# Other dense steps for filling a scratch table, and rows loaded whole at the start of the second expert pass

**Profiler page.** One profiled execution on the slowest core, in us unless ns is written; L12 is line 12 of the kernel. 1 busy time (PEld: TensorE's weight loads), 2 busy tenths in 40 slices (PEclk: granted clock), 3 DMA queues, 4 the chain that ended last, 5 costly groups with the idle time before them and its releaser, 6 DMA issues.

```text
span 831.4 us, 20806 instructions
## 1 busy us (share of the span) xinstructions
PE 743.6 (89%) x5453; PEld 654.7 (79%) x5458; DVE 671.1 (81%) x2291; ACT 587.0 (71%) x1683; POOL 578.8 (70%) x774
## 2 busy tenths in 40 slices
PE   8999999999999999999999987987885789998860
PEld 5887888888788888888885787987784689998750
DVE  5999999999999999999998788867873456765540
ACT  5997999998899999899984465645652456765530
POOL 6586677777677767766666377777776467777776
PEclk9999999999999999999999999989998999999995
DMA  7897799999999889433311799999985999999622
GB/s 227 169 254 227 208 278 279 298 296 287 286 302 296 273 270 279 122 103 97 96 59 60 237 310 323 313 318 313 313 290 211 267 389 404 405 398 330 206 102 101
DMA packets 132879, 207.76 MB, mean 250 GB/s; under 512 B 34975, under 2 KB 67231, under 8 KB 132791
## 3 DMA queue, kind: packets, MB, share of 16 engines
q1 hardware_dynamic: 103719, 123.43, 45.9%
q0 software_dynamic: 28784, 83.02, 32.6%
q10 hardware_dynamic: 288, 0.27, 0.1%
HBM read 93.14 MB, written 109.33 MB: 244 GB/s over the span
## 4 chain that ended last, share of the span: by engine, by line
PE 34%; DVE 24%; issue 13%; POOL 11%; DMA 11%; ACT 4%; SPq 3%; DVEq 0%; POOLq 0%; ACTq 0%
POOL out_rows L728 7%; PE ps_q L807 5%; DVE y L1287 4%; DMA we<-row_in 3%; DVE scaled L1274 3%; DVE st L1177 3%; DMA bins<-row_in,put_at 3%; DMA row_in<-bins 3%; PE ps_att L775 2%; PE ps_mg L829 2%; DVE att L1254 2%; DVE kv L1260 2%; PE ps_q L928 2%; PE ps_q L929 2%; PE ps_q L930 2%
## 5 line engine op out<-in xcount | busy, mean ns | idle before, releaser
L700 POOL DMA_INDIRECT bins<-rows x128 | 129.2, 1009 | 69.9 <-POOL rows L691 47.9
L728 POOL DMA_INDIRECT out_rows<-y,put_at x135 | 130.8, 969 | 57.3 <-issue 37.0
L728 POOL DMA_INDIRECT bins<-row_in,put_at x135 | 130.9, 970 | 53.5 <-issue 45.3
L807 PE MATMUL ps_q<-h_t,wq 128*128 128x256 f32 x512 | 131.9, 380 | 2.2 <-ACT h_t L1055 2.2
L807 PEld LDWEIGHTS ps_q<-h_t,wq 128*128 128x128 f32 x512 | 91.7, 189 | 16.3 <-ACT h_t L1055 3.9
L1177 DVE BATCH_NORM_STATS2 st<-y 128x6 f32<-128x512 f32 x128 | 89.6, 701 | 6.4 <-DMA y<-in_x 4.2
L928 PE MATMUL ps_q<-we_head,row_head 128*128 x288 | 87.9, 305 | 5.9 <-DVE row_rest L1467 5.9
L587 POOL TENSOR_TENSOR c_rest<-c_sb,c_head 128x240 fp32r<-128x240 f32 x64 | 47.6, 743 | 59.0 <-DVE y L1287 55.8
L675 POOL TENSOR_TENSOR y<-y,beta_sb 128x512 f32<-128x512 f32 x64 | 85.0, 1328 | 0.8 <-DVE y L1287 0.8
L1125 ACT ACTIVATE ps_q<-ps_q,row_in 128x256 f32<-128x256 f32 x128 | 51.9, 444 | 43.4 <-PE ps_q L930 42.8
L930 PE MATMUL ps_q<-we,row_head 128*128 x288 | 81.5, 283 | 0.0
(11 more groups left out here) (216 smaller groups left out, 2327.4 us busy)
## 6 DMA issues: line engine op xcount, KB each, us to landing
bins<-zeros SPq DMA_DIRECT2D x35, 1024.0 KB, 4.7
row_in<-bins SPq DMA_DIRECT2D x120, 260.0 KB
row_in<-bins SPq DMA_DIRECT2D x150, 132.0 KB, 2.0
y<-in_x SPq DMA_DIRECT2D x64, 256.0 KB
c_sb<-in_ctx_t SPq DMA_DIRECT2D x64, 120.0 KB, 2.7
we<-in_we_t SPq DMA_DIRECT2D x8, 512.0 KB, 5.2
we<-be_dram POOLq DMA_DIRECT2D x8, 512.0 KB, 8.8
we<-row_in POOLq DMA_DIRECT2D x8, 512.0 KB, 7.3
```

Of the source, the lines that this page charges most:

```text
L700: pool.indirect_dma_start(out=bins[0], in_=r[:, t, :], out_offset=bass.IndirectOffsetOnAxis(ap=r[:, t, POS_COL:POS_COL + 1].bitcast(I32), ...
L728: pool.indirect_dma_start(out=bins[1] if k == 0 else out, in_=row_in[:, t, :] if k == 0 else y[:, t, :], out_offset=bass.IndirectOffsetOnA ...
L807: mm = pe.matmul(ps_q[dc][:, 0:S], wq[:, c, dc * P:(dc + 1) * P], h_t[:, c, :, :], start=(c == 0), stop=(c == KC - 1))
```

**Old kernel.**

- median of 3 runs (lowest to highest): 834.35 us (833.31 to 835.29)
- the profiled execution, its span: 833.14 us, 831.4 us
- PE busy, PEld: 743.6 us (89%), 654.7 us
- DVE, ACT, POOL busy: 671.1 us (81%), 587.0 us, 578.8 us
- dense stage, first pass, second pass, roughly: 0 to 460 us, 460 to 632 us, 643 to 832 us
- bytes moved by DMA: 207.76 MB, mean 250 GB/s
- row load of 132 KB, of 128 KB, issue to landing: 2.0 us, 3.1 us
- piece of 1,024 KB for `bins1`, issue to landing: 4.7 us

**Task.**

```python
x = x + xattn(ctx_1024, layernorm(x), Wq, bq, Wk, bk, Wv, bv, gamma, beta)
t = layernorm(x)
weights = softmax(t @ gate_w.T)
top2_w, top2_idx = top_k(weights, 2)
y = relu(einsum('nh,edh->ned', t, expert_w) + expert_b)
out = sum(take(y, top2_idx) * top2_w)
x = x + out
```

**Modification.** The pieces of `bins1` are filled in the last 34 of those steps from 12 to 62 in which neither `add_bias` nor `subtract_heads` is issued: 16, 17, 20, 22, 25, 26, 28, 29, 32, 34, 36 to 38, 40 to 42, 44 to 46 and 48 to 62. Steps 60 to 62 load no batch. And every row tile of the second pass is loaded whole, with one transfer of 260 KB.

```diff
--- before.py
+++ after.py
@@ -64,7 +64,9 @@
 SUM_STEP = SLABS + 2
 FIRST_FOLD, FOLD_STEPS = SUM_STEP + 2, 3
 FIRST_HEAD = FIRST_FOLD + FOLD_STEPS
-SPLIT_PAIRS, PART_LAG = 8, 2
+BIAS_STEPS = [FIRST_FOLD + FOLD_STEPS * g for g in range(GROUPS)]
+REST_STEPS = [FIRST_HEAD + 2 * GROUP * (g + 1) for g in range(GROUPS)]
+FILL_STEPS = [s for s in range(LEAD, NB - 1) if s not in BIAS_STEPS + REST_STEPS][-FILLS:]
 RB = 4
 LOG_EXP_SET = 6
 
@@ -405,7 +407,6 @@
         s_py = sem("pair_multiplied")
         s_y = sem("pair_result_ready")
         s_loc = sem("second_position_step")
-        s_part = [sem(f"partial_sums_loaded{n}") for n in range(SPLIT_PAIRS)]
         s_sum2 = sem("pair_rows_summed")
         s_put = [sem(f"pair_rows_put{n}") for n in range(PAIRS)]
 
@@ -495,8 +496,8 @@
                     load(nxt)
                 if s.c < LEAD:
                     prepare_experts(s.c)
-                if LEAD <= s.c < LEAD + FILLS:
-                    fill_second(s.c - LEAD)
+                if s.c in FILL_STEPS:
+                    fill_second(FILL_STEPS.index(s.c))
 
             dense_steps(step, 0, NB)
 
@@ -533,26 +534,15 @@
             def load_second(k, i):
                 firsts = rows_of(k, i)
 
-                def load_part(j, low, high, landed):
-                    for t in range(2 * j, 2 * j + (1 if mixed_pair(i, j) else 2)):
-                        first = first_trip(i) and t == 0 and landed is s_in[0]
-                        sp.dma_start(row_in[:, t, low:high], bins[k][bass.ds(firsts[t], P), low:high]
-                                     ).then_inc(s_in0 if first else landed, 16)
-
                 if first_trip(i):
                     for j in range(PAIRS):
                         sp.wait_ge(s_put[j], put_count(1, 0, j))
-                    for j in range(SPLIT_PAIRS + PART_LAG):
-                        if j < SPLIT_PAIRS:
-                            load_part(j, D, FULL, s_in[j])
-                        if j >= PART_LAG:
-                            load_part(j - PART_LAG, 0, D, s_part[j - PART_LAG])
-                    for j in range(SPLIT_PAIRS, PAIRS):
-                        load_part(j, 0, FULL, s_in[j])
-                else:
-                    for j in range(PAIRS):
+                for j in range(PAIRS):
+                    if not first_trip(i):
                         sp.wait_ge(s_sum2, pair_number(k, i, j) - PAIRS + 1)
-                        load_part(j, 0, FULL, s_in[j])
+                    for t in range(2 * j, 2 * j + (1 if mixed_pair(i, j) else 2)):
+                        landed = s_in0 if first_trip(i) and t == 0 else s_in[j]
+                        sp.dma_start(row_in[:, t, 0:FULL], bins[k][bass.ds(firsts[t], P), :]).then_inc(landed, 16)
 
             expert_bodies(sp, load_first, 0, peel_first=1, peel_last=1)
             expert_bodies(sp, load_second, 1, peel_first=1, peel_last=1)
@@ -704,12 +694,10 @@
                             in_offset=None).then_inc(s_row[f.buf(4)], 16)
                 if 0 <= s.c < SLABS - 1:
                     add_slab(s.c + 1)
-                g, n = divmod(s.c - FIRST_FOLD, FOLD_STEPS)
-                if 0 <= g < GROUPS and n == 0:
-                    add_bias(g)
-                for g in range(GROUPS):
-                    if s.c == FIRST_HEAD + 2 * GROUP * (g + 1):
-                        subtract_heads(g)
+                if s.c in BIAS_STEPS:
+                    add_bias(BIAS_STEPS.index(s.c))
+                if s.c in REST_STEPS:
+                    subtract_heads(REST_STEPS.index(s.c))
 
             dense_steps(step, 0, NB + 3)
             pool.wait_ge(s_prefill, 2 * 16 * FILLS)
@@ -1526,8 +1514,6 @@
                     sum_tile(j, 0, ps_y[j % YB])
                     at = sum_tile(j, 1, ps_y[j % YB])
                 else:
-                    if isinstance(number, int) and number < TRIPS * PAIRS + SPLIT_PAIRS:
-                        dve.wait_ge(s_part[j], 32)
                     if not (isinstance(number, int) and number < (TRIPS + 1) * PAIRS):
                         dve.wait_ge(s_put[j % PAIRS], put_count(k, i, j))
                     out_of = ps_y[j % YB]
@@ -1552,7 +1538,8 @@
                 if k == 0:
                     locate(slice(0, 2), 0, s_loc0, 0)
                 else:
-                    dve.wait_ge(s_part[0], 32)
+                    dve.wait_ge(s_in0, 16 * (k + 1))
+                    dve.wait_ge(s_in[0], rows_loaded(k, 0, 0))
                     place_pair(0)
                 dve.wait_ge(s_y0, k + 1)
                 sum_one(0).then_inc(s_sum0, 1)
```

**After the run.** Faster: a run takes 0.75% less time than it did.

| | kernel before | kernel after |
|---|---|---|
| median (lowest to highest), 9 runs each | 834.35 us (832.04 to 835.44) | 828.14 us (826.79 to 832.08) |
| ratio, 95% interval | | 0.9925 (0.9908 to 0.9942) |
| span of the profiled execution | 831.4 us | 827.0 us |

The change makes the kernel 6.2 us faster; 828.4 us was forecast.

What follows compares the result with a forecast made beforehand. The prediction took TensorE and the DMA engines, both full in the second pass, to carry the gain at its start to the end; 834.35 - 2.5 - 3.5 = about 828.4 us, range 823.5 to 833.0.

Steps and rivals of the forecast that it cites:

- 2.5 us for the fills: Dense stage, about 120 to 300 us: moving fills out of steps with a weight transfer gains 2.5 us.
- 3.5 us for the loads: Start of the second pass: loading the first eight pairs as whole rows gains 3.5 us net.
- the size of the halves: Start of second pass: 132 and 128 KB halves move 257 and 286 GB/s, against 404 with whole rows.
- 4.5 of TensorE's 6.4 us of waits: Second pass, 652 to 680 us: of 6.4 us TensorE loses, mostly waiting for rows, 4.5 us come back.
- The charge: Start of second pass: 260 KB must land before the first transposes, costing about 0.5 us for each of two tiles.
- a slowing by full DMA engines: Dense stage, about 120 to 300 us: VectorE gets less done while fills and weight transfers fill the engines, roughly 5 us lost.
- the half: Dense stage: 19 fills stay between the weight transfers, so only half of the loss comes back, 2.5 us.
- The other side: End of dense stage: last four fills, 4.2 MB issued almost together, delay it; first tile later; about 837 us; slower 0.08.

**Why the prediction was right, and where its mechanism was off.**

The time was right: 828.4 us forecast, 828.14 us measured, against 834.35 us before. So were the two terms, 2.5 us for the fills and 3.5 us for the loads: with the fills alone changed the kernel took 0.9965 (0.9952 to 0.9977) of the time before, 2.9 us less, and with the loads alone 0.9961 (0.9946 to 0.9975), 3.3 us less. The causes were right only in part, and that both terms came out so close was partly luck.

**The loads: the main cause is SyncE's pace of issuing.** The prediction said that the engines move only 257 to 286 GB/s with half rows, and took the size of the halves to be the reason. The rate was right, and so was the place: TensorE waits for rows at the start of the second pass, 6.43 us from 652 to 680 us before and 0.93 us after. The reason given was not the one that decides. SyncE starts a load every 0.53 us; with four loads a pair that is 2.13 us, and TensorE works a pair off in 1.87 us. Whole tiles take two loads, 1.07 us. Small packets alone, with one load a tile and 1.46 us a pair, kept the gain (830.74 us, 0.9957). Large packets with two loads a tile of 64 partitions each, 2.61 us a pair, made the kernel slower than before (837.33 us, 1.0042). With whole rows and 64-byte loads added behind each tile, the gain held at 1.70 us a pair (831.03 us) and was gone at 2.34 us (834.85 us). And the old half rows, their issues shared between SyncE and ScalarE, gave the gain without any whole row in the first eight pairs (829.25 us, 0.9942). Small packets do move slower, 310 and 357 GB/s where whole rows reach 370 and 404 at about the same share of busy engines, but for eight pairs TensorE doesn't need more than 4.26 MB in 15.0 us, 284 GB/s. Four loads of 130 KB in 2.13 us are 250 GB/s. Issued as slowly as that, the ninth pair's load went out 17.0 us behind the first, in place of 9.0, and its rows were there at 23.8 us; why they came over 6 us behind their issue isn't shown.

The Trainium skill, "DMA: Bandwidth & Descriptors", section "Why small descriptors are slow (HBM only)", gives a fixed overhead of about 3 cycles a packet; for 33 and 65 beats of 32 bytes that would be an estimate of 4% between packets of 1,056 and 2,080 bytes. The records here have medians of 47 and 85 ns for the two, 9% more a byte for the smaller: a small effect by both, and the measurement is the larger. The rates above differ by 12 and 16%, more than either.

**What the pass gets back: GpSimd's scatters decide, not TensorE's waits.** The prediction took 4.5 of TensorE's 6.4 us of waits back, charged 1.0 us for the later first tile, and let the rest reach the end because TensorE and the DMA engines are both full behind it. In fact GpSimd sets the pace there: it starts one row scatter per tile every 1.27 us, 2.55 us a pair, where TensorE needs 1.87, and from the 13th scatter to the last every kernel took 155.3 to 155.6 us. What reaches the end is how much sooner the 13th starts, 24.6 us behind the first load after and 29.6 us before. Of TensorE's waits 5.5 us came back, and its lead is then spent: from 740 to 780 us it is busy 32.22 us after and 34.56 us before. The charge was nothing: the first transposes start 0.7 us later, but the first scatter starts 7.2 us behind the first load in both kernels. The second pass became 5.1 us shorter in these two traces, and 4.3 us by the mean of five traces with split loads (184.5 us) and two with whole ones (180.2 us). Net, 3.5 us were forecast; the runs with the loads alone changed gave 3.3 us (2.1 to 4.5), less than their traces. Whether the first pair was split made no difference: kept split, the kernel took 827.77 us (0.9921). Some of the waits' harm was the clock, which the prediction left out: from the end of the longest wait, 4.08 us before the ninth pair, TensorE was granted 1.2 GHz for 3.41 us, and in the kernel after 2.4 GHz throughout that stage's first 130 us. The 13th scatter then came 5.9 us behind the ninth pair's transposes, where at 2.4 GHz an earlier one came 4.5 us behind the pair that it waited for; so about 1 us of its delay, by an estimate.

**The fills: the size was right, the cause too wide.** The prediction read what VectorE gets less done from 120 to 300 us as a slowing by full DMA engines, 5 us, and took half, with no row for the half. In fact the dense stage became 2.3 us shorter (from step 8 to step 63 it takes 374.9 us, the mean of eight traces with the early fills, and 372.6 us, the mean of four with the change's), and by the same means three steps became 2.6 us shorter and the next, 34, 0.2 us longer: 21, 29 and 33 take 7.50, 8.07 and 7.30 us before and 7.16, 6.79 and 6.81 us after. In each, ScalarE is about to overwrite the buffer of negated weight heads and has to wait until the transfer of weight rests issued two steps earlier has read it. With a 1 MB fill in the same step that transfer lands in 7.3 us (median) and not 5.4 (median of eight in either kernel). Of the 34 fills, 14 stood in steps with a transfer into the expert weights, seven of them in steps with weight rests. Moving only those seven gave the whole shortening of the stage (372.45 us; the kernel 831.74 us, 0.9974). Placing fills in exactly those steps, with the same number late, removed it (375.94 us; 834.67 us, 1.001). Full DMA engines alone cost nothing that could be measured: steps 22, 23 and 28 take 6.65, 6.79 and 7.66 us before and 6.65, 6.78 and 7.66 us after, and besides 21, 29, 33, 34 and 44 no step from 8 to 62 differs by more than 0.15 us between any two of the 14 traces, with a fill in it or without. Nor does the working give 5 us from the counts of instructions, as it says: 134 against the mean of 130 and 121 would be 11 us over those 180, and only the busy time, 34.54 against 33.67 of 35 us, gives 4.5. That half of it met the measured gain was luck.

**The other side.** The prediction's case for slower was a burst of the last four fills that delays the last row scatters of the dense stage. The burst came, but too early to do that: SyncE issues the four from 417.3 to 427.3 us, and from 417 to 430 us the DMA share is 1.02 (0.21 before), while TensorE is busy for all 13.00 us in both kernels. From 440 to 460 us the share is 0.17 after and 0.18 before, and the last scatter starts 15.4 us behind GpSimd's last sum of x and beta in both.

What stays open: why one queue's load costs 0.53 us of SyncE when the issuing instruction is recorded with 0.33 us, why a load of 64 partitions costs 0.65 us, and at which pace between 1.70 and 2.13 us a pair the gain goes.

**What to carry to other kernels.**

Before splitting a load so that its urgent half lands first, count the issues on its queue. Here a load cost its queue 0.53 us, four loads a pair were 2.13 us, and the split cost 3.3 us of the kernel's time to make the first transposes 0.7 us earlier, which gained nothing. If the split is wanted, give the second half to another engine's queue. Find the engine that sets the pace of the whole stage, here GpSimd with a scatter every 1.27 us, and read a change at the stage's start by when that engine first runs without a gap; idle time of a faster engine overstates it. Bulk traffic that has slack should be kept out of the few steps whose transfers have a deadline; which ones these are is read from the waits, not from the DMA share.

**What the runs showed of the hardware.**

- A load of 128 partitions in one block a row costs SyncE 0.53 us whether it carries 130 or 260 KB; in two blocks a row 0.73 us; one of 64 partitions, half the size, 0.65 us; a load of 64 bytes behind another about 0.32 us.
- GpSimd starts one scatter of a tile's rows every 1.27 us when it waits for nothing, 0.97 us of it recorded as the instruction, in all 14 kernels.
- Towards the end of a wait of 4.08 us for rows TensorE's granted clock fell from 2.4 to 1.2 GHz for 3.41 us (granted clock 0.50, 666.65 to 670.06 us before); four transposes then took 1.12 us in place of 0.60.
- A DMA share near 1 did not mean that the engines could move no more: with the same small loads issued from two engines, 336 GB/s moved where 254 had (648 to 652 us), at shares of 1.02 and 0.96.
- The start of this kernel varies by 2.8 us between the traces (step 8 starts at 65.7 to 68.6 us), more than the dense stage gains. One trace of each kernel misled the first theory here; lengths between two marks inside a stage repeat within about 0.4 us when nothing waits.
